# Order of scores, weighting and looks in the attention steps of an eight-core transformer kernel

## The diff under test

In steps in which something passes through the looks' ring (`between` is not empty), the number of scores made ahead of the weighting goes from 3 (LEAD_SCORES) to 4 (HG). Steps without looks keep 2. The loop `for m in range(lead, HG)` is then empty in steps with looks.

```diff
                 between = [job for job, _ in through_ring(s)]
                 early = between[:max(0, len(between) - max(2, sum(job[0] != "mx" for job, _ in at_step[s])))]
-                lead = LEAD_SCORES if between else 2
+                lead = HG if between else 2
                 for m in range(lead):
                     score(s, m)
                     if m == 0:
                         for job in early[:max(0, len(early) - 2)]:
                             make(job)
                 for job in early[max(0, len(early) - 2):]:
                     make(job)
                 if s >= LAG and between:
                     weigh(s - LAG)
                 elif s >= LAG:
                     weigh(s - LAG, 0, WEIGH_HALF)
                 for m in range(lead, HG):
                     score(s, m)
                     if s >= LAG and not between and m == lead:
                         weigh(s - LAG, WEIGH_HALF, T)
                 for job in between[len(early):]:
                     make(job)
```

## The program it belongs to

```python
# first stage: causal self attention and cross attention, 16 heads of 16 channels
att = jnp.einsum('bhqd,bhkd->bhqk', q, k) * scale            # 512 x 512, causal
y = jnp.einsum('bhqk,bhkd->bhqd', softmax(att), v)
attc = jnp.einsum('bhqd,bhkd->bhqk', qc, kc) * scale         # 512 x 1601
y = y + jnp.einsum('bhqk,bhkd->bhqd', softmax(attc), vc)
x = x + (y @ Wp + bp)
# then two local-attention layers, not touched
# last stage: cross attention again
scores = jnp.einsum('bhqd,bhkd->bhqk', qh, kh) * scale       # 512 x 1601
x = x + softmax(scores) @ vh -> heads joined @ Wo + bo
# then a mixture of eight experts, not touched
```

## The kernel as it stood

| | before |
|---|---|
| time, median of 3 | 877.03 us (874.79 to 878.08) |
| the profiled execution's own time | 874.28 us |
| its span on the slowest core | 872.5 us (cores 864.0 to 872.5) |
| granted TensorE clock, by core | 0.972 to 0.983 |
| PE busy | 781.7 us (90%) |
| PEld busy | 377.7 us (43%) |
| DVE busy | 471.6 us (54%) |
| ACT busy | 459.8 us (53%) |
| POOL busy | 165.0 us (19%) |

### One profiled run, no edit

One profiled execution on the slowest core, in us unless ns is written; L12 is line 12 of the kernel. 1 busy time (PEld: TensorE's weight loads), 2 busy tenths in 40 slices (PEclk: granted clock), 3 DMA queues, 4 the chain that ended last, 5 costly groups with the idle time before them and its releaser, 6 DMA issues. The chain is left out here.

```text
span 872.5 us, 16427 instructions; the slowest of 8 cores (864.0 to 872.5 us)
## 1 busy us (share of the span) xinstructions
PE 781.7 (90%) x4899; PEld 377.7 (43%) x4899; DVE 471.6 (54%) x797; ACT 459.8 (53%) x998; POOL 165.0 (19%) x233
## 2 busy tenths in 40 slices
PE   5879999999988888898998999988799998998998
PEld 2434323223233344456665555643222222254898
DVE  3258777875771035865356454337988886015221
ACT  4436776777667623444446145233368887941221
POOL 5430211321303003321040230120100101103200
PEclk9979999999999999999999999999999999997999
DMA  6998401111003108200000000059200256007000
GB/s 149 133 185 118 53 16 29 55 30 29 13 2 82 55 8 254 73 1 1 1 2 1 2 1 2 1 93 168 33 1 2 15 194 207 14 2 198 21 2 13
DMA packets 55025, 49.21 MB, mean 56 GB/s; under 512 B 22313, under 2 KB 46014, under 8 KB 54942
## 3 DMA queue, kind: packets, MB, share of 16 engines
q1 hardware_dynamic: 54942, 48.16, 25.4%
HBM read 40.48 MB, written 6.05 MB: 53 GB/s over the span
## 5 line engine op out<-in xcount | busy, mean ns | idle before, releaser
L896 DVE TENSOR_REDUCE first_mx<-first_ps 128x2 f32<-128x1024 f32 (+4 forms) x136 | 144.2, 1096 | 53.2 <-PE first_ps L975 34.7
L867 ACT ACTIVATE first_prob<-first_ps 128x512 f32<-128x512 f32 (+4 forms) x272 | 135.4, 564 | 41.9 <-PE first_ps L1003 31.8
L896 DVE TENSOR_REDUCE last_mx<-last_ps 128x2 f32<-128x1024 f32 (+1 forms) x104 | 117.1, 1179 | 20.8 <-PE last_ps L975 20.0
L867 ACT ACTIVATE last_prob<-last_ps 128x512 f32<-128x512 f32 (+1 forms) x208 | 111.9, 598 | 27.1 <-PE last_ps L1003 26.2
L1003 PE MATMUL last_ps<-last_late_qpack,last_late_kpack 112*128 112x512 bf16 (+1 forms) x208 | 65.9, 388 | 3.5 <-ACT last_prob L867 2.2
L1003 PE MATMUL first_ps<-first_cross_qpack,first_cross_kpack 112*128 112x512 bf16 (+1 forms) x208 | 65.2, 387 | 2.8 <-ACT first_prob L867 1.3
L1018 PE MATMUL last_ps<-last_prob,all_late_vals 128*17 128x512 f32 (+3 forms) x536 | 58.3, 507 | 0.8 <-ACT last_work L851 0.8
L1018 PE MATMUL first_ps<-first_prob,first_cross_vals 128*17 128x512 f32 (+2 forms) x496 | 57.2, 533 | 0.7 <-ACT first_work L851 0.6
L975 PE MATMUL first_ps<-first_cross_kpack,first_cross_qpack 48*128 48x512 bf16 (+1 forms) x256 | 37.6, 340 | 11.6 <-DMA first_cross_qpack<-cross_qspill 7.0
L1003 PEld LDWEIGHTS last_ps<-last_late_qpack,last_late_kpack 112*128 112x128 bf16 (+1 forms) x208 | 16.9, 98 | 69.4 <-issue 67.2
L1961 PE MATMUL local_ps<-local_hnT,local_w 128*128 128x256 f32 (+1 forms) x192 | 44.6, 382 | 1.7 <-DVE local_hnT L1793 1.1
(11 more groups left out here) (337 smaller groups left out, 1276.4 us busy)
## 6 DMA issues: line engine op xcount, KB each, us to landing
tail_w<-in_L_ffn_W SPq DMA_DIRECT2D x8, 1024.0 KB, 13.0
first_cross_kpack<-cross_kspill SPq DMA_DIRECT2D x24, 200.1 KB, 6.7
last_late_kpack<-late_kspill SPq DMA_DIRECT2D x24, 200.1 KB, 7.1
moe_w<-in_L_ffn_W SPq DMA_DIRECT2D x8, 512.0 KB, 8.2
local_w<-in_L_ffn_w SPq DMA_DIRECT2D x2, 1364.0 KB
late_kspill<-first_beside_parts SPq DMA_DIRECT2D x6, 300.8 KB, 4.1
first_work<-first_den_spill SPq DMA_DIRECT2D x28, 64.0 KB, 2.1
first_cross_qpack<-cross_qspill SPq DMA_DIRECT2D x24, 64.0 KB, 5.5
```

The costliest lines, as they stand in the source:

```text
L867: nc.scalar.activation(prob[0:rows, i % PROBS, q0:T], ps[0:rows, SCORE_BANK + i % S2_RING, q0:T], ACT.Exp, scale=SCALE).then_inc(exp_done, 1)
L896: nc.vector.tensor_reduce(out, src, AX_X, ALU.max).then_inc(jobs.taken["dve"], 1)
```

## Expected

The prediction took TensorE as the limit: 0.45 us of wait less 0.1 saved gives +0.35 us a step, 31 us over 88 steps, less 6 absorbed, +25 us. It forecast 902 us, range 888 to 914.

## On the chip

New time over old: 1.0436, so slower.

The changed kernel takes 915.77 us (median of 4 runs, 912.99 to 928.59) against 877.56 us for the kernel before; the ratio is 1.0436 with a 95% interval of 1.0378 to 1.0494. It is slower by about 38 us. (The highest run is one in which one die ran at a lower clock; the ratio leaves such runs out.)

What follows compares the result with a forecast made beforehand.

Steps and rivals of the forecast that it cites:

- TensorE bounds the steps with looks: Stretch 640 to 760 us: TensorE is busy 115.05 of 120 us, so time lost or gained on its queue reaches the end.
- The fourth score waits for the first exp, about 0.45 us: Steps with looks: fourth score due at 693.71, its bank free at about 694.1; TensorE stands about 0.45 us.
- A switch between kinds of matmul is saved, 0.1 us a step: TensorE's queue: with the fourth score behind the third, one switch goes, saving about 0.1 us in each step.
- 88 steps: Looks fill steps 0 to 51 of 68 in the first stage, 0 to 35 of 52 in the last; 31 us together.
- 6 us absorbed where TensorE already waits for VectorE: Where a third job stands in the ring TensorE already waits, and causal steps have narrower exps: 6 us taken off.
- The fourth exp, held up by the weighting through the eleven buffers, gains nothing: ScalarE gains nothing: a step's fourth exp waits for the weighting of two steps back, now behind the score.
- The way to the other side, VectorE's pace hiding the wait: If looks' steps ran at VectorE's pace, only 88 x 0.1 stays saved: 869 us; faster by over 0.5% got 0.05.

## Afterwards

### Why the prediction had the direction and the mechanism right, and the size wrong

The forecast was 902 us, range 888 to 914; the changed kernel took 915.77 us, so the time lay outside the range.

The main cause of the outcome: there are three banks for scores, and the fourth score of a step can't start before the step's first exp has freed its bank. Put behind the third, it waits, mostly 0.46 us by the profile's count, 34 times in the last stage and 51 in the first, and TensorE, which in the last stage was busy 115.05 of 120 us before, can do nothing else meanwhile. Its waits for exps went from 4.0 to 44.0 us. With looks (TensorE's other matmuls of these steps) put in the gap and a twelfth exp buffer, in the last stage alone, the fourth score still ahead of the weighting, the kernel took 876.45 us, ratio 1.0006; with the gap left open it took 888.96 us. There the wait makes the difference. For both stages together: with the first exp of such a step cut from 512 to 64 columns in both kernels, so that the bank comes free sooner, the two orders lay 11 us apart instead of 38.

- *TensorE bounds the steps with looks.* Right. Two looks, four scores and a weighting filled 2.60 us with no gap before; the step is 3.11 us now, and the two attention stages account for 37.3 of 38.7 us of the span.
- *The fourth score waits for the first exp, about 0.45 us.* Right in kind, small in size. The prediction counted from the moment at which the weighting used to start, 0.75 us after the first score; from there the wait is 0.53 us (1.28 us from first to fourth score). Its own terms, 0.54 us to the exp's start and 0.60 of exp, end 0.39 after that moment, so its 0.45 left 0.06 for the handover from the exp's end to the score's start. The handover takes 0.14 us, in the changed kernel and also in one with the looks moved, where another score waited for another exp. The Trainium skill, "Perfetto Trace Analysis", section "DVE / Act Engine Instruction", says that the semaphore's update is seen by the other engines only after the end that the profiler reports; that a part of the handover lies there agrees with the 0.14 us, though no run here divides it.
- *A switch between kinds of matmul is saved, 0.1 us a step.* This is the step that failed most: the saving was booked twice. Scores in a row start 0.22 us apart, but the weighting starts 0.32 us after the third, so the 0.75 already held the switch from scores to weighting. Without a wait the fourth score would start at 0.66, and the next kind of matmul 0.31 after it; it started at 1.28, 0.62 late, and the step grew by that less the switch, 0.62 - 0.1, about the 0.51 measured (3.11 against 2.60). A wait counted from 0.75 has the saving in it. The prediction took 0.1 off once more, and so got +0.35 a step where +0.51 came.
- *88 steps.* Right for the looks: they are in 52 and 36 steps of the program's order, and 51 and 34 fourth scores waited. Three more steps, two in the first stage and one in the last, have no look but values or copied maxima in the same ring; they too take the new order, and the forecast left them out.
- *6 us absorbed where TensorE already waits for VectorE.* About right: 88 x 0.51 is 45 us, of which 37.3 came. TensorE's waits for the looks' maxima in the first stage, at the looks and the other jobs of their ring, fell from 9.8 to 6.0 us; the rest wasn't traced. The last stage's hardly moved (7.4 us in both).
- *The fourth exp, held up by the weighting through the eleven buffers, gains nothing.* Right: it starts 0.65 us late, and a twelfth buffer in the last stage changed nothing (ratio 1.0425 against 1.0436). It isn't always harmless: where looks stood between the third and the fourth score with eleven buffers, the same delay moved into the next step's third score, 0.33 us in most of 34 waits of the last stage, and the kernel took 940.31 us, with a lower clock in the first stage as a further part of that loss (0.88 from 100 to 150 us, where it was 1.00).
- *The way to the other side, VectorE's pace hiding the wait.* It didn't: VectorE, too, now waits longer, 36.1 us for the looks of the last stage where it was 20.0. (88 steps times 0.1 us off 877 would have been 868 us, not 869.)

With 0.51 a step and 88 steps less the same 6, the sum would have been 877 + 45 - 6 = 916 us. That this meets the measured time so well is in part luck, as the 6 was a guess.

### What to carry to other kernels

A ring of n buffers allows n producer instructions in a row; the next one waits for start-to-start of the whole round trip (producer's latency, consumer's duration, handover back), less what the n instructions fill: here 1.28 us less three times 0.22. Lay other work of the in-order engine into that gap, as the order of before did with the weighting, and as looks did just as well in the last stage once the ring of exp buffers had room. Count a wait and a saved switch from the same moment: a wait counted from where the next kind of work used to start has the saved switch in it.

### What the runs showed of the hardware

The round trip through a score's bank is 0.54 us from the matmul's start to the exp's start, 0.60 us of exp on 512 columns, and 0.14 us from its end to the start of the matmul it frees; the three gave the start of the waiting score to 0.01 us in the steps looked at of three kernels (the changed one, the same with a twelfth exp buffer, and the one with the looks between the third and fourth score), and the last of them was 0.14 or 0.15 us at all 85 fourth scores that waited in the changed kernel. The first of them is longer where ScalarE has another job in hand: in the changed kernel the first exp of the step at 164.48 us started 0.82 us after its score, and the fourth score's wait was 0.74 us. The profile's idle figure (0.46 us) understates such a wait by the modelled tail of the last matmul before it, 0.38 less 0.22 us: by starts it is 0.62. The Trainium skill, "Perfetto Trace Analysis", section "Tensor Engine Instruction", states that the profiler estimates a matmul's end and that the semaphore comes after it; this agrees with the first score of a row, whose matmul row is 0.39 us long while its exp starts 0.54 us after its start. In the last stage's stretch of 120 us with the new waits the granted clock was 0.98, against 1.00 before; from 640 to 760 us it was 0.97 in the kernel with looks in the gap and the twelfth buffer, which has no such waits there and took 876.45 us, so no cost is put down to it.
